# Attention and feed-forward layer on one core: turned sums ahead of the products, high products ahead of low ones, other banks for the fourth row tile

## The chip, the core and the metric

One core of a Trainium2 chip runs the whole layer in one launch. The metric is the device time of the launch in microseconds. Engines: TensorE (PE; PEld is its weight load), VectorE (DVE), ScalarE (ACT), GpSimd (POOL), SyncE (SP, which issues the DMAs).

## The reference

Two sandwich layers on x of 2 x 2048 x 128, float32: x = x + norm(attention(norm(x))), then x = x + norm(ffn(norm(x))).

```python
q = (x @ wq)                      # 8 heads of 128
k_lat, v_lat = x @ wk_down, x @ wv_down      # 2 groups of 32 latents, shared by 4 heads each
k, v = k_lat @ wk_up, v_lat @ wv_up
scores = q @ k.T * 128 ** -0.5, causal;  probs = softmax(scores);  y = (probs @ v) @ wo
h = silu(x @ w1 * s1) * (x @ w2 * s2)        # 128 -> 512
h = gelu(h @ h1 * sh1);  h = gelu(h @ h2 * sh2);  out = h @ w3 * s3     # ternary weights
```

## The kernel before, in words

Three blocks follow each other; at the end of each all engines meet.

**prepare** folds wk_up into wq (`psA`, copied to `q_w`) and wv_up into wo (`psW`, copied to `wo_eff`), then takes the 4096 tokens in eight groups of 512. For a group DVE finds mean and variance (`moments`), POOL the reciprocal deviation, DVE normalises, PE turns and multiplies (`psK`, `psQ`, `psV`), ACT copies the high parts out (`kh`, `qh`, `vp`), DVE takes the low parts (`kl`, `ql`), POOL splits the values in three. SP stores the parts in DRAM, from two alternating sets of buffers: the copy of a group's keys (L458) waits until the stores of the group two before have landed (`stored`). After group 5 (`j == QG + 1`) SP also loads the first head's operands of batch element 0. PE begins only when nine loads are in (`w_loaded`).

**attend** runs eight heads. A head has eight jobs (two batch elements by four groups of 512 queries) and 40 steps, one for each pair of key tiles: 2, 4, 6 and 8 steps for the four jobs of an element. Row maxima are found ahead, from scores with queries as rows (`scores_q`, 80 chunks a head, DVE reduces them), turned by PE (`turn_maxima`) and put by ACT as extra rows into `qs` (`mrow`), so that the second scores (`scores_k`, keys as rows) come out less the maximum. At step p PE does, in this order: two chunks of `scores_q`, `scores_k` of pair p + 3 (`LAG`), `multiply(p)`, then, if the job of pair p - 1 ended with it, `turn_sums`, then maxima to be turned. ACT at step p: `exponentials` of pair p + 3 (two of 0.5 us, or one), maxima rows, and `acc_out` if a job ended with pair p, which waits for `pv_done` and copies the job's sums from `acc` to `acc_sb`. POOL takes from each exponential what bfloat16 drops (`take_rest`, L745); in the last head DVE takes some of them (`on_vector`). `multiply` does per key tile one product with the high half of the exponentials (L1052) and one with the rest (L1054), after waiting for the rest of its pair. `turn_sums` (L1034) turns the 99 x 512 sums; DVE adds their three parts. The jobs alternate between two accumulators.

The last head also runs the first group of the feed-forward's front (`NEXT`).

**finish** takes the eight groups again. Per group PE does eight input products (w1 and w2 for four row tiles `m` of the hidden 512) in `inputs`: banks ring 0 to 3, psY, psO, and for m = 3 ring 2 and ring 3 again, which waits for DVE's second product (`prod_done`). Then `project` of the next group's attention output into psX (L200), two hidden layers of 4 x 4 tiles into ring 0 to 3, and w3. DVE normalises psX (L259) between the remainders `low` (L1273); ACT's Gelu gives `hi` (L1244) and `full` (L1247).

The lines that set the order in attention:

```python
if p < STEPS and (k := pair_at(p + LAG, last)) is not None:
    scores_k(k, h * STEPS + k, h)
if p < STEPS - 1:
    multiply(p, h, turned)
if (job := ended(p - 1)) is not None:
    turn_sums(job, h * JOBS + job)
```

Of the kernel before, what the change touches and what calls it, by code (L numbers as in the profile page):

```python
# [121 lines left out]
def load_qk(sp, A, q_dram, k_dram, h, e):  # L122
# [8 lines left out]
    for n, part in enumerate((0, 1, 0)):  # L131
        sp.dma_start(A["ks"][e][n * LAT:(n + 1) * LAT, :].bitcast(F32),
                     k_dram[part, ds(h // REP * LAT, LAT), tok]).then_inc(A["qk_loaded"][e], 16)

# [152 lines left out]
def prepare(nc, W, A, x, wqT, wkd, wvd, wkuT, wvuT, wo, ffn_w, s1, s2, sh1, sh2, s3,  # L287
            q_dram, k_dram, v_dram):

    with ExitStack() as ctx:  # L290
# [26 lines left out]
        vf = [sb(f"vf{u}", [P, KV, TPG, LAT], F32) for u in range(2)]  # L317
        zeros = sb("zeros", [P, KV, TPG, LAT], F32)
# [26 lines left out]
        d2 = sem("dve_ones")  # L345
# [11 lines left out]
        with nc.Block() as block:  # L357

            @block.sync
            def _(sp):  # L360
# [5 lines left out]
                sp.dma_start(wo_sb[:, :, :], wo.rearrange("(h d) m -> d h m", d=HD)).then_inc(w_loaded, 16)  # L366
                sp.wait_ge(consts, 1)
                for r in range(REP):
                    sp.dma_start(wvu_pad[:, r, r, :], wvuT).then_inc(w_loaded, 16)
# [3 lines left out]
                for j in range(GROUPS):  # L373
                    u = j % 2
                    tok = slice(j * GT, (j + 1) * GT)
                    sp.wait_ge(lo_ready, 3 * (j + 2))
                    for c in range(KV):
                        sp.dma_start(q_dram[0, c * P:(c + 1) * P, tok], qh[u][:, c, :].bitcast(F32))\
                          .then_inc(stored[u], 16)
                    sp.dma_start(k_dram[0, :, tok], kh[u][:, :].bitcast(F32)).then_inc(stored[u], 16)  # L380
                    sp.dma_start(k_dram[1, :, tok], kl[u][:, :].bitcast(F32)).then_inc(stored[u], 16)
                    sp.wait_ge(v_ready, j + 1)
                    sp.dma_start(v_dram[:, :, j * TPG:(j + 1) * TPG, :], vp[u][:, :, :, :]).then_inc(stored[u], 16)
                    if j == QG + 1:
# [8 lines left out]
            def _(pool):  # L393
# [22 lines left out]

                def rstd_of(j, u):
# [23 lines left out]
            def _(act):  # L441
# [3 lines left out]
                act.wait_ge(qw_ready, 2)  # L445
                act.activation(W["wo_eff"][:, :, :], psW[:, :, :], ACT.Copy).then_inc(w_ready, 1)
# [6 lines left out]
                for i in range(GROUPS // 2):  # L453
                    for u in range(2):
# [13 lines left out]
                        act.activation(vp[u][:, :, :, 0:LAT], v, ACT.Copy).then_inc(vf_ready, 1)  # L468

            @block.vector  # L470
            def _(dve):
# [33 lines left out]
                for e in range(BATCH):  # L505
                    dve.memset(A["ks"][e][SROWS:P, :].bitcast(F32), 0.0).then_inc(d2, 1)
                for n in range(2):
                    dve.memset(A["mcols"][n][:, :, :], 0.0).then_inc(d2, 1)
                dve.wait_ge(d2, BATCH + 2)
                for e in range(BATCH):  # L510
                    dve.memset(A["ks"][e][SROWS:SROWS + 2, :].bitcast(F32), 1.0)
                for n in range(2):
                    dve.memset(A["mcols"][n][:, :, SROWS + 1], PSHIFT)
# [23 lines left out]
            def _(pe):  # L537
                pe.wait_ge(w_loaded, 16 * 9)
# [4 lines left out]
                last.then_inc(qw_ready, 1)  # L543
                for c in range(KV):
                    for r in range(REP):
                        last = pe.matmul(psW[:, c, :], wvu_pad[:, r, :, :].rearrange("p a l -> p (a l)"),
                                         wo_sb[:, c * REP + r, :], start=(r == 0), stop=(r == REP - 1))
# [11 lines left out]
                for i in range(GROUPS // 2):  # L559
                    for u in range(2):  # L560
# [16 lines left out]
                        last.then_inc(proj_ready, 1)  # L577

# [98 lines left out]
def attend(nc, W, A, F, ffn_w, q_dram, k_dram, v_dram):  # L677

    with ExitStack() as ctx:
# [34 lines left out]
        y_weighed = sem("y_weighed")  # L714
        y_read = sem("y_read")
# [32 lines left out]
        with nc.Block() as block:  # L748

            @block.sync  # L750
            def _(sp):
# [4 lines left out]

                for u in range(2):
                    sp.wait_ge(A["latents_stored"][u], STORES * 16 * (GROUPS // 2 + 1))
# [22 lines left out]
            def _(pool):  # L781
# [7 lines left out]

                for k in range(LAG):  # L790
                    if not on_vector(k):
                        take_rest(pool, k, rest_pool)
# [626 lines left out]
```

## Time and profile before

| what | value |
|---|---|
| median of 3 runs | 874.18 us (872.26 to 874.19) |
| profiled execution, its own time | 872.7 us |
| its span | 870.8 us |
| PE busy | 821.4 us (94%) |
| POOL busy | 651.0 us (75%) |
| DVE busy | 627.4 us (72%) |
| ACT busy | 550.5 us (63%) |
| mean granted clock of PE | 0.978 |

Times in the rows are microseconds from the start of the span. A timeline row reads: start, length, engine, line, operation, out<-in, shapes; in brackets the idle time of the engine before it and what ended it. Busy PE is modelled from pipelined matmuls: 100% of a window means that no gap shows in it, not that PE is at its peak.

### The profile page before, as it was taken

The page shows a single profiled execution, that of the slowest core. Times are in us where ns is not written, and L with a number is a line of the kernel's source. Part 1 is how long each engine was busy: PE and PEld are TensorE (multiplying, and loading weights), DVE is VectorE, ACT ScalarE, POOL GpSimd, SP SyncE. Part 2 cuts the span into 40 slices and gives each one's busy share as a digit, 9 for nine tenths or more (in the row PEclk, how much of TensorE's full clock was granted, in tenths as well). Part 3 has the DMA queues.
Part 4 walks back from the last instruction along what each step waited for, and adds up shares of the span by engine and source line. Part 5 has one row for each costly group of instructions (what it writes and reads, how often), then busy time and mean ns, then how long its engine had stood idle before and what let it go on. Part 6 is the DMA issues. An engine that isn't in the chain of part 4 may idle for free. (4 is left out here: it accounts for less than half of the span.)

```text
span 870.8 us, 13394 instructions
## 1 busy us (share of the span) xinstructions
PE 821.4 (94%) x4470; PEld 597.4 (69%) x4470; DVE 627.4 (72%) x1702; ACT 550.5 (63%) x1004; POOL 651.0 (75%) x500
## 2 busy tenths in 40 slices
PE   5869999999999999999999999999988999999995
PEld 4436677777767777777776776777656777777764
DVE  7848777777777777677777777777765777877665
ACT  2542666666656666665666666666656787677873
POOL 3541999999999999999999999999972444443332
PEclk9985999999999999999999999999999999999998
DMA  5579230330412303213043040331001011000000
GB/s 152 173 210 311 81 92 24 86 92 1 109 42 51 92 18 92 64 46 92 1 109 78 15 100 27 74 92 49 1 1 49 25 37 37 22 28 1 13 13 26
DMA packets 25206, 57.14 MB, mean 66 GB/s; under 512 B 4656, under 2 KB 13872, under 8 KB 21808
## 3 DMA queue, kind: packets, MB, share of 16 engines
q1 hardware_dynamic: 25136, 56.25, 23.9%
q8 instruction: 38, 0.62, 0.3%
q14 instruction: 32, 0.26, 0.1%
HBM read 37.32 MB, written 14.20 MB: 59 GB/s over the span
## 5 line engine op out<-in xcount | busy, mean ns | idle before, releaser
L745 POOL TENSOR_TENSOR rest<-prob 128x896 f16<-128x896 f32 (+2 forms) x315 | 505.2, 1633 | 51.7 <-ACT prob L846 51.7
L846 ACT ACTIVATE prob<-s_t 128x512 f32<-128x512 f32 (+1 forms) x576 | 302.8, 574 | 185.7 <-PE s_t L1008 96.3
L893 DVE TENSOR_REDUCE mpart<-s_max 128x1 f32<-128x512 f32 x384 | 255.8, 687 | 108.6 <-PE s_max L989 106.7
L989 PE MATMUL s_max<-ks,qs 96*128 96x512 f32 (+3 forms) x640 | 225.4, 435 | 8.1 <-DVEq L881 7.1
L1052 PE MATMUL acc<-prob,vs 128*99 128x512 bf16 (+3 forms) x640 | 223.9, 355 | 6.5 <-DVE rest L745 3.5
L1054 PE MATMUL acc<-rest,vs 128*99 128x512 f16 (+3 forms) x640 | 213.8, 345 | 0.0
L1008 PE MATMUL s_t<-qs,ks 128*128 128x512 f32 (+3 forms) x640 | 192.0, 377 | 0.0
L889 DVE CUSTOM_DVE_ANT_0 s_max<-s_max,mask_q 128x128 f32<-128x128 f32 (+3 forms) x256 | 125.2, 494 | 35.8 <-PE s_max L989 35.7
L989 PEld LDWEIGHTS s_max<-ks,qs 96*128 96x128 f32 x640 | 110.4, 195 | 29.1 <-DMA ks<-k_parts 7.2
L1008 PEld LDWEIGHTS s_t<-qs,ks 128*128 128x128 f32 x640 | 116.9, 191 | 17.0 <-ACT prob L846 0.4
L1052 PEld LDWEIGHTS acc<-prob,vs 128*99 128x99 bf16 x640 | 79.8, 125 | 48.2 <-issue 6.7
L1054 PEld LDWEIGHTS acc<-rest,vs 128*99 128x99 bf16 x640 | 79.5, 124 | 41.3
L1329 PE MATMUL f_ring<-f_hi,ffn_w_hi 128*128 128x512 f32 x256 | 102.5, 400 | 1.8 <-DVE f_lo L1273 1.2
L1332 PE MATMUL f_ring<-f_lo,ffn_w_hi 128*128 128x512 f32 x256 | 100.1, 391 | 0.0
L1199 POOL TENSOR_TENSOR f_lo<-f_full,f_hi 128x512 fp32r<-128x512 f32 x16 | 20.3, 1289 | 67.6 <-ACT f_hi L1228 67.6
L1244 ACT ACTIVATE f_hi<-f_ring,scale_h 128x512 fp32r<-128x512 f32 x64 | 44.3, 692 | 42.0 <-PE f_ring L1332 42.0
L1273 DVE TENSOR_TENSOR f_lo<-f_full,f_hi 128x512 fp32r<-128x512 f32 x80 | 56.0, 716 | 20.2 <-ACT f_full L1247 19.2
L1329 PEld LDWEIGHTS f_ring<-f_hi,ffn_w_hi 128*128 128x128 f32 x256 | 48.1, 188 | 13.7 <-ACT f_hi L1244 2.0
L830 ACT ACTIVATE qs<-acc 32x512 fp32r<-32x512 f16 x64 | 37.8, 590 | 29.3 <-PE acc L1026 27.8
L1332 PEld LDWEIGHTS f_ring<-f_lo,ffn_w_hi 128*128 128x128 f32 x256 | 48.1, 188 | 9.2
L1001 PE MATMUL s_t<-mask_k,identb 128*128 128x128 bf16 x256 | 45.4, 229 | 0.0
L1247 ACT ACTIVATE f_full<-f_ring,scale_h 128x512 f32<-128x512 f32 x64 | 44.1, 690 | 0.0
(147 smaller groups left out, 925.0 us busy)
## 6 DMA issues: line engine op xcount, KB each, us to landing
ks<-k_parts SPq DMA_DIRECT2D x48, 256.0 KB, 6.4
qs<-q_parts SPq DMA_DIRECT2D x46, 256.0 KB, 4.3
vs<-v_parts SPq DMA_DIRECT2D x16, 396.0 KB, 5.4
q_parts<-qh SPq DMA_DIRECT2D x16, 256.0 KB, 2.4
q_parts<-ql SPq DMA_DIRECT2D x2, 2048.0 KB, 14.0
ql<-y_lat SPq DMA_DIRECT2D x8, 512.0 KB, 2.9
ffn_w_raw<-in_ffn_w SPq DMA_DIRECT2D x8, 352.0 KB, 3.0
out<-f_res SPq DMA_DIRECT2D x7, 256.0 KB, 2.3
```

The source lines that it names most:

```text
L745: eng.tensor_tensor(rest[n][:, 0:width], prob[n][:, 0:width], prob[n][:, :].bitcast(BF16)[:, 1::2][:, 0:width], ALU.subtract).then_inc(don ...
L846: act.activation(prob[k % NP_BUF][:, at:at + width], s_t[n % ST_BANKS][:, 0:width], ACT.Exp, scale=ESCALE).then_inc(exp_done, 1)
L889: dve.tensor_tensor_reduce(out=scores, in0=scores, in1=mask_q[:, GT - width:GT], scale=1.0, scalar=LOWEST, op0=ALU.add, op1=ALU.max, accum ...
L893: dve.reduce_max(found, scores, AX.X).then_inc(max_done, 1)
L989: pe.matmul(bank[:, 0:width], qs[e][0:SROWS, q:q + P], ks[e][0:SROWS, c * GT:c * GT + width], start=True, stop=True).then_inc(smax_ready, 1)
L1001: return pe.matmul(bank[:, at:at + P], W["identb"][:, :], mask_k[:, :], start=False, stop=True)
L1008: last = pe.matmul(bank[:, at - base:at - base + width], ks[pair.e][:, kt * P:(kt + 1) * P], qs[pair.e][:, pair.g * GT + q0:(pair.g + 1) * ...
L1052: pe.matmul(acc[pair.job % 2][0:VC, q0:GT], v, high[:, at:at + GT - q0], start=(pair.first and half == 0), stop=False)
L1054: last = pe.matmul(acc[pair.job % 2][0:VC, q0:GT], v, rest[p % NP_BUF][:, at:at + GT - q0], start=False, stop=pair.last and half == 1)
L1273: dve.tensor_tensor(lo[layer % 2][:, m, :], full[:, m, :], hi[layer % 2][:, m, :].bitcast(F32), ALU.subtract).then_inc(lo_dve, 1)
L1329: pe.matmul(bank, wh, high, start=first, stop=False)
L1332: return pe.matmul(bank, wh, low, start=False, stop=last)
```

## The change

In attend: the turned sums of an ended job stand in front of the next step's products; the products with the high halves of both key tiles come first, after a wait for the exponentials alone, then both low ones after the wait for the rest. In finish: the w2 product of the fourth row tile goes to psX, `project` to ring 3, with other waits. In prepare: PE waits for four loads instead of nine, the product for `wo_eff` comes after the last group; memsets move from DVE to POOL, those of the key rows to the start of attend, and PE waits for them before its first `scores_k`; the operands of element 0 are loaded after group 4, and the last two groups are stored at its start.

```diff
+def store_qk(sp, A, q_dram, k_dram, j):
+
+    u, tok = j % 2, slice(j * GT, (j + 1) * GT)
+    stored = A["latents_stored"]
+    for c in range(KV):
+        sp.dma_start(q_dram[0, c * P:(c + 1) * P, tok], A["qh"][u][:, c, :].bitcast(F32)).then_inc(stored[u], 16)
+    sp.dma_start(k_dram[0, :, tok], A["kh"][u][:, :].bitcast(F32)).then_inc(stored[u], 16)
+    sp.dma_start(k_dram[1, :, tok], A["kl"][u][:, :].bitcast(F32)).then_inc(stored[u], 16)
+
+
+def store_v(sp, A, v_dram, j):
+
+    sp.dma_start(v_dram[:, :, j * TPG:(j + 1) * TPG, :], A["vp"][j % 2][:, :, :, :])\
+      .then_inc(A["latents_stored"][j % 2], 16)
@@ prepare, SyncE
-                sp.dma_start(wo_sb[:, :, :], wo.rearrange("(h d) m -> d h m", d=HD)).then_inc(w_loaded, 16)
+                sp.dma_start(wo_sb[:, :, :], wo.rearrange("(h d) m -> d h m", d=HD)).then_inc(wo_loaded, 16)
                 for r in range(REP):
-                    sp.dma_start(wvu_pad[:, r, r, :], wvuT).then_inc(w_loaded, 16)
+                    sp.dma_start(wvu_pad[:, r, r, :], wvuT).then_inc(wo_loaded, 16)
-                for j in range(GROUPS):
+                for j in range(GROUPS - 2):
                     sp.wait_ge(lo_ready, 3 * (j + 2))
...
-                    if j == QG + 1:
+                    if j == QG:
@@ prepare, POOL
+                for n in range(2):
+                    link(pool.memset(A["mcols"][n][:, :, :], 0.0))
+                    pool.memset(A["mcols"][n][:, :, SROWS + 1], PSHIFT)
@@ prepare, ACT, behind q_w
-                act.wait_ge(qw_ready, 2)
-                act.activation(W["wo_eff"][:, :, :], psW[:, :, :], ACT.Copy).then_inc(w_ready, 1)
...
@@ prepare, ACT, behind the last group
+                act.wait_ge(qw_ready, 2)
+                act.activation(W["wo_eff"][:, :, :], psW[:, :, :], ACT.Copy).then_inc(w_ready, 1)
@@ prepare, DVE
-                for e in range(BATCH):
-                    dve.memset(A["ks"][e][SROWS:P, :].bitcast(F32), 0.0).then_inc(d2, 1)
-                for n in range(2):
-                    dve.memset(A["mcols"][n][:, :, :], 0.0).then_inc(d2, 1)
-                dve.wait_ge(d2, BATCH + 2)
-                for e in range(BATCH):
-                    dve.memset(A["ks"][e][SROWS:SROWS + 2, :].bitcast(F32), 1.0)
-                for n in range(2):
-                    dve.memset(A["mcols"][n][:, :, SROWS + 1], PSHIFT)
@@ prepare, PE
-                pe.wait_ge(w_loaded, 16 * 9)
+                pe.wait_ge(w_loaded, 16 * 4)
...
+                pe.wait_ge(wo_loaded, 16 * (1 + REP))
+                for c in range(KV):
+                    for r in range(REP):
+                        last = pe.matmul(psW[:, c, :], wvu_pad[:, r, :, :].rearrange("p a l -> p (a l)"),
+                                         wo_sb[:, c * REP + r, :], start=(r == 0), stop=(r == REP - 1))
+                last.then_inc(qw_ready, 1)
@@ attend, SyncE
+                for j in (GROUPS - 2, GROUPS - 1):
+                    store_qk(sp, A, q_dram, k_dram, j)
+                    store_v(sp, A, v_dram, j)
@@ attend, POOL
+                for e in range(BATCH):
+                    pool.memset(ks[e][SROWS:P, :].bitcast(F32), 0.0).then_inc(ks_cleared, 1)
+                for e in range(BATCH):
+                    pool.wait_ge(ks_cleared, e + 1)
+                    pool.memset(ks[e][SROWS:SROWS + 2, :].bitcast(F32), 1.0).then_inc(ks_set, 1)
@@ attend, PE, multiply
-                    pe.wait_ge(rest_dve if on_vector(number) else rest_pool, rests_before(number) + 1)
+                    pe.wait_ge(exp_done, FREE_ST + units_before(number + 1))
                     high = prob[p % NP_BUF][:, :].bitcast(BF16)[:, 1::2]
                     for half, (kt, q0, at, _) in enumerate(pair.tiles):
                         v = vs[pair.e][:, kt, :]
                         pe.matmul(acc[pair.job % 2][0:VC, q0:GT], v, high[:, at:at + GT - q0],
                                   start=(pair.first and half == 0), stop=False)
+                    pe.wait_ge(rest_dve if on_vector(number) else rest_pool, rests_before(number) + 1)
+                    for half, (kt, q0, at, _) in enumerate(pair.tiles):
+                        v = vs[pair.e][:, kt, :]
                         last = pe.matmul(acc[pair.job % 2][0:VC, q0:GT], v, rest[p % NP_BUF][:, at:at + GT - q0],
                                          start=False, stop=pair.last and half == 1)
@@ attend, PE, body
+                        if (job := ended(p - 1)) is not None:
+                            turn_sums(job, h * JOBS + job)
                         if p < STEPS - 1:
                             multiply(p, h, turned)
-                        if (job := ended(p - 1)) is not None:
-                            turn_sums(job, h * JOBS + job)
@@ attend, PE
+                pe.wait_ge(ks_set, BATCH)
@@ finish
+        inputs[7] = psX
@@ finish, DVE
-                        F.attention_moments(dve, j + 1, psX)
-                        F.attention_normalise(dve, j + 1, psX)
+                        F.attention_moments(dve, j + 1, ring[3])
+                        F.attention_normalise(dve, j + 1, ring[3])
@@ finish, PE
                             if m == 3:
-                                pe.wait_ge(prod_done, MT * j + 2)
+                                pe.wait_ge(silu_done, MT * j + 2)
...
-                            pe.wait_ge(nrm_ready, j + 1)
-                            F.project(pe, j + 1, psX)
+                            pe.wait_ge(prod_done, MT * j + 2)
+                            F.project(pe, j + 1, ring[3])
...
+                            if layer == 1 and j + 1 < GROUPS:
+                                pe.wait_ge(nrm_ready, j + 2)
                             hidden(w, layer, j, 3, range(MT))
```

## Rows read from the trace of the kernel before

**Rows 1.** Windows by stage: busy of PE, PEld, DVE, ACT, POOL, granted clock, DMA

```profile
39.70:43.10 3.40, 3.40 (x8) 1.85 (x9) 2.22 (x11) 1.19 (x2) 1.78 (x3) 0.51 0.59 199
...
65.14:80.70 15.56, 14.75 (x40) 8.87 (x41) 14.48 (x41) 1.55 (x3) 0.00 (x0) 0.50 0.90 260
...
84.10:586.00 501.90, 498.52 (x2923) 358.00 (x2923) 370.12 (x962) 326.72 (x628) 476.79 (x304) 1.00 0.27 66
```

**Rows 2.** Waits of PE in one head, 301.4 to 372.7 us: total, times, longest

```profile
PE acc L1052 <- ACT qs L830: 0.3, 1, 0.3
```

**Rows 3.** Timeline around four ended jobs of that head, ACT and PE

```profile
302.15 0.60 ACT L838 ACTIVATE acc_sb<-acc 99x512 f32<-99x512 f32 x1
302.31 0.39 PE L1052 MATMUL acc<-prob,vs 128*99 128x512 bf16 x1
...
308.96 0.60 ACT L838 ACTIVATE acc_sb<-acc 99x512 f32<-99x512 f32 x1
309.05 0.39 PE L1052 MATMUL acc<-prob,vs 128*99 128x512 bf16 x1
...
319.87 0.60 ACT L838 ACTIVATE acc_sb<-acc 99x512 f32<-99x512 f32 x1
320.19 0.39 PE L1052 MATMUL acc<-prob,vs 128*99 128x512 bf16 x1
...
334.74 0.60 ACT L838 ACTIVATE acc_sb<-acc 99x512 f32<-99x512 f32 x1
334.97 0.40 PE L1052 MATMUL acc<-prob,vs 128*99 128x512 bf16 x1 [0.29 <-ACT qs L830]
```

**Rows 4.** Timeline at the end of attention, the last job's copy

```profile
656.50 0.60 ACT L838 ACTIVATE acc_sb<-acc 99x512 f32<-99x512 f32 x1 [1.06 <-PE acc L1054]
...
657.19 0.36 PE L1034 MATMUL acc<-ident,acc_sb 99*128 99x99 f32 x2
```

**Rows 5.** Waits of PE in the last head, 586 to 661 us

```profile
PE acc L1052 <- DVE rest L745: 3.5, 3, 1.9
```

**Rows 6.** Start of the projections: issue and landing of the fourth weight load, PE

```profile
3.74 0.43 SPq L365 DMA_DIRECT2D wvd_sb<-in_wvd  x1
...
9.30 3.62 PE L541 MATMUL psA<-wku,y_lat 128*128 128x32 f32 x16 [9.30 <-DMA wvu_pad<-in_wvuT]
...
16.61 0.63 PE L555 MATMUL psT<-ident,y_lat 128*128 128x128 f32 x4 [0.36 <-DVE y_lat L500]
...
wvd_sb<-in_wvd SPq DMA_DIRECT2D x1, 32.0 KB, 3.6
```

**Rows 7.** End of the projections: windows of loads and stores, then the timeline

```profile
55.80:64.40 8.60, 2.25 (x12) 1.39 (x10) 1.88 (x3) 2.10 (x5) 3.42 (x5) 0.76 0.99 231
64.40:70.00 5.60, 4.30 (x14) 2.96 (x14) 3.95 (x14) 0.59 (x1) 0.00 (x0) 0.50 0.96 350
...
47.57 0.54 SPq L383 DMA_DIRECT2D v_parts<-vp  x1
...
54.36 1.01 SPq L126 DMA_DIRECT2D qs<-q_parts  x2
...
57.35 0.59 ACT L458 ACTIVATE kh<-psK 64x512 fp32r<-64x512 f32 x1 [2.36 <-DMA v_parts<-vp]
...
61.06 0.66 POOL L438 TENSOR_TENSOR vp<-vf,vp 128x256 bf16<-128x256 f32 x1
...
63.55 0.60 SPq L383 DMA_DIRECT2D v_parts<-vp  x1
65.14 1.09 PE L989 MATMUL s_max<-ks,qs 96*128 96x128 f32 x3 [7.10 <-DVEq L881]
```

**Rows 8.** One group of the feed-forward, PE's input products and DVE

```profile
714.02 0.39 PE L1332 MATMUL f_psO<-ql,ffn_w_hi 128*128 128x512 f32 x1
714.65 0.50 PE L1329 MATMUL f_ring<-ql,ffn_w_hi 128*128 128x512 f32 x1 [0.25 <-DVE f_full L1280]
...
722.70 0.69 DVE L1273 TENSOR_TENSOR f_lo<-f_full,f_hi 128x512 fp32r<-128x512 f32 x1 [0.21 <-ACT f_full L1247]
```

More of the change, by code:

```diff
@@ L317, in prepare @@
         vf = [sb(f"vf{u}", [P, KV, TPG, LAT], F32) for u in range(2)]
+        A["qh"], A["kh"], A["kl"], A["vp"] = qh, kh, kl, vp
         zeros = sb("zeros", [P, KV, TPG, LAT], F32)
@@ L344, in prepare @@
         d1 = sem("dve_chain")
-        d2 = sem("dve_ones")
+        wo_loaded = sem("wo_loaded")
         p1 = sem("pool_chain")
@@ L372, in _ @@
                     sp.dma_start(W[n][:, :], s).then_inc(ffn_loaded, 16)
-                for j in range(GROUPS):
-                    u = j % 2
-                    tok = slice(j * GT, (j + 1) * GT)
+                for j in range(GROUPS - 2):
                     sp.wait_ge(lo_ready, 3 * (j + 2))
[L377 to L381, printed above, removed]
+                    store_qk(sp, A, q_dram, k_dram, j)
                     sp.wait_ge(v_ready, j + 1)
-                    sp.dma_start(v_dram[:, :, j * TPG:(j + 1) * TPG, :], vp[u][:, :, :, :]).then_inc(stored[u], 16)
-                    if j == QG + 1:
+                    store_v(sp, A, v_dram, j)
+                    if j == QG:
                         for u in range(2):
@@ L542, in _ @@
                                      start=True, stop=True)
[L543 to L547, printed above, removed]
                 last.then_inc(qw_ready, 1)
@@ L714, in attend @@
         y_weighed = sem("y_weighed")
+        ks_cleared, ks_set = sem("ks_cleared"), sem("ks_set")
         y_read = sem("y_read")
@@ L754, in load_w @@
                       .then_inc(w_loaded, 16)
+                for j in (GROUPS - 2, GROUPS - 1):
+                    store_qk(sp, A, q_dram, k_dram, j)
+                    store_v(sp, A, v_dram, j)
                 for u in range(2):
```

## The prediction

> **What bounds the kernel now.** I read the windows by stage first [rows 1]. There are three stages: the projections to about 65 us, attention to 658, and the feed-forward to the end. In the long window from 84.1 to 586 us TensorE (PE) is busy for 498.52 of 501.90 us at a granted clock of 1.00; GpSimd (POOL) comes next with 476.79, VectorE (DVE) and ScalarE (ACT) have a quarter or more to spare. The waits of one head, 71.3 us long, say the same: the only wait of a PE matmul in it is 0.3 us [rows 2]. So in attention every gap put into PE's stream goes to the end undiminished, and nothing that merely speeds another engine gains anything. The reader should keep PE's order in mind: it runs its stream in order, so a wait in front of one thing holds everything behind it.
>
> The second view is the timeline around the end of a job [rows 3]. After a job's last product ACT copies the sums out of PSUM (0.60 us), but that copy stands in ACT's queue behind the exponentials of two steps on. PE meanwhile does the next two score chunks, the scores of the step three ahead and then that step's four products; only then it turns the sums. The products are what hides the copy: in all four pairs of rows PE starts the first product before the copy has ended.
>
> **The turned sums moved in front of the products.** The wait for the copy now stands where the first product stood. The copy ends at 302.75, 309.56, 320.47 and 335.34; PE would be there at 302.31, 309.05, 320.19 and 334.97 [rows 3]. So it would wait 0.44, 0.51, 0.28 and 0.37 us. The second four jobs repeat the first (338, 345 and 355 us: 0.44, 0.51, 0.28), but for the eighth, whose sums are turned after the last step, at a place that the edit leaves alone. Together 2.83 us a head. Neither side of this difference depends on the edit: the copy follows the exponentials, which follow the scores that PE issues in the step before, and PE's way from there to the wait is unchanged.
>
> To this comes the waking. The one row in which PE waits for such a copy with nothing of its own left shows 656.50 + 0.60 = 657.10 to the first turn at 657.19, so 0.09 us [rows 4]. It is the only such row and I take it: 7 x 0.09 = 0.63 us a head; bounds 0 and 0.15. The turns themselves cost the same in both places. Sum: 8 x (2.83 + 0.63) = 27.7 us. Queued behind the wait are all products, the scores after them, and so ACT, DVE and POOL; they have room and give nothing back. The sums come to DVE about 0.4 us earlier, which nobody waits for.
>
> **High products first.** The values' remainders come from POOL, and only the two low products need them now. In the seven heads in which PE hardly waits for them this is worth nothing. In the last head PE waits three times, 3.5 us in all, for a remainder taken on DVE [rows 5]. Each time the two high products (about 0.45 us) can run in the wait: 1.2 us gained. The last head's waits will also swallow part of the 3.46 us added in it, I take a third: another 1.2. Together -2.4. Loading the same values four times as before costs nothing new. Whether a high product behind a high one starts sooner or later than behind a low one no row shows; high to low is 0.23 us and low to high 0.22, so over 320 steps I bound it by -3 and +3 and take 0.
>
> **The projections.** PE started at 9.30 us because it waited for all nine loads, the last a piece of the padded value weights; now it waits for four, the last issued at 3.74 and landing 3.6 us later, at 7.3 [rows 6]. DVE's memsets are gone, so the first normalised rows wait only for x. The first turn stood at 16.61, behind 7 us of weight products; now only the first half, 3.62 us, stands ahead, plus the copy of q_w, about 11.5: 5.1 us earlier. From group 2 on DVE also needs the rest of x, which is loaded behind the weights and may hold it a little: bounds are half and all of the 5.1, and I take 4.8, near the upper one, since nothing else on DVE is in the way. The second half of the weight products, under 3.7 us, moves into PE's idle stretch of 7.10 us after the last group [rows 7].
>
> The end of this stage gives part of it back. The loads of the first batch element are issued one group earlier, ahead of the stores of group 5, and the copy of group 7's keys waits until those have landed (it waited 2.36 us already, to 57.35 [rows 7]). These loads kept the DMA engines full for 8.6 us at 231 GB/s, from 55.8 to 64.4, having been issued from 54.36 on; two groups' stores took 5.6 us at 350 GB/s, so 2.8 for one [rows 7]. On the old time scale they are now issued when group 4's last store is, at 47.57 + 0.54 = 48.1, which is 6.3 earlier: they fill 49.5 to 58.1, group 5's stores follow to 60.9. The key copy comes at 61.0 instead of 57.35, and POOL's last instruction, which ended at 61.72, at 65.4. SyncE no longer holds the block, since groups 6 and 7 are stored in the next one; its last issue ended at 64.15 and attention began 1.0 us later, at 65.14. So now it begins at 66.4: 1.2 later, less 4.8 = **-3.6 us**. Bounds: -7.2 if the stores are not held behind the loads, +1 if the start gains least and the loads run slower.
>
> Costed at nothing: the four memsets of the key rows, now on POOL before its first remainder, and PE's wait for them. POOL has no instruction at all between 65.14 and 80.70 [rows 1]; each could take over 3 us. The stores of groups 6 and 7 and the second element's loads behind them have that same stretch and more, as the second element is scored some 12 chunks after it. The memsets of mcols stand on POOL before it is needed. Without that cover a memset would add its full length ahead of the scores.
>
> **The fourth row tile's banks.** PE waited 0.25 us before the last pair of input products and, with the weight load laid bare, stood 0.63 from the one before instead of 0.23 [rows 8]; a little later another 0.1. That is 0.5 us a group, at six of eight groups. But DVE's remainder of the first hidden tile starts at 722.70 after DVE stood idle for 0.21 us, so what is ahead of it, the normalisation, ends at 722.49: only 0.21 us of the 0.5 gets through, as that chain goes on over DVE to the next turn. 6 x 0.21 = **-1.3 us**; bounds -4 and +1. The new wait for the normalisation is met at 722.49; PE comes to it only in the last quarter of the first hidden layer, and I cost it at nothing; if it were late, it would take the 1 us of the upper bound.
>
> **Sum** against the profiled execution's own 872.7 us: +27.7 - 2.4 - 3.6 - 1.3 = +20.4, so 893.1. The median of the runs shown, 874.2, is 1.5 above the profiled one; I forecast 894.6.
>
> **Rivals.**
> *The wait is met after all (0.07, about 868).* The place is the copy's place in ACT's queue. It decides from the point where the copy ends 0.3 to 0.5 us earlier against PE than in rows 3, for instance if PE's other gaps grow. Then there remain -1.2 (last head), -3.6 and -1.3: 874.2 - 6.1 = 868.1. For it: ACT is busy 65% only. Against it: ACT stands behind work that PE itself releases.
> *Half of it is absorbed (0.08, about 881).* If POOL, at 95% of the window, rather than PE sets the pace in part of the steps, PE's gaps are partly filled by waits that vanish: 894.6 - 13.9. Against it stands the 0.3 us of rows 2.
> *The clock falls (0.02, about 960).* After its idle stretch of 7.10 us PE ran at 0.50, and once before, from 39.70, 3.40 us at 0.51 [rows 1], the lower level of 1.2 GHz. If each added gap did that, a stretch like it loses about half its length, 1.7 us; over some 40 of 55 gaps that is 65 us. Against it: the gaps that the long window has, as the 0.3 us of rows 2, left its clock at 1.00 [rows 1]. The Trainium skill's page "TensorE: Matmul & The Clock Gate", section "A second HAM failure mode: psum-queue depth-cycling", describes short idles between groups of matmuls that make the clock swing; by that rule the time would be this rival's.
> *The waits are longer (0.04, above 902)*, if the projections also lose by the stores behind the loads.
> The forecast itself holds 0.79.
>
> A measurement of this kernel can tell about 0.3% from no change, 2.6 us. The range reaches from half absorbed, 881, to the sum with its upper bounds partly taken, 902. Faster 0.07 (the first rival), within 0.3% 0.02, slower 0.91.
>
> **What would show it.** In the profile after: a new row among the waits, PE's turn of the sums waiting for ACT's copy, some 55 times, 0.3 to 0.6 us each, 25 to 28 us in all, and a head of 74.8 us instead of 71.3. Attention's first score at about 62. PE's first matmul at 7.3, its first turn at 11.5; the key copy of group 7 waiting some 6 us for a store. In the feed-forward a group of 24.6 us instead of 24.84 and no wait before the last input pair. If heads keep 71.3 us, the main step is wrong; if they come out longer than 76, the waking was mis-sized.

## The result and the profile after

The changed kernel takes 890.85 us (median of four runs, 889.85 to 893.32); the kernel before took 873.87 beside it on the same chip. The ratio is 1.0216, 95% interval 1.0184 to 1.0248: **2.2% slower**, by its interval at least 1.8%. The profiled execution took 893.32 us with a span of 891.5; that of before 872.70 with 870.8. The sum of the prediction was made against that execution: +20.4 forecast, +20.6 measured.

The first view is the windows by stage. The window of 501 us inside attention stands against the third row of [rows 1]; its columns are the same.

```profile
84.00:585.00 501.00, 483.45 (x2796) 343.49 (x2794) 354.22 (x923) 311.69 (x598) 457.69 (x290) 1.00 0.26 64
```

PE, busy for all but 3.4 us of such a window before, now stands idle for 17.6 us of it. The other engines fell along with it: nothing took PE's place as the bound, PE waits. Its granted clock is still 1.00. The view of waits over the whole span says for whom (total us, times, longest):

```profile
PEld acc L1051 <- ACT acc_sb L855: 38.5, 56, 1.1
...
PE acc L1051 <- ACT acc_sb L855: 18.9, 49, 0.7
...
PE acc L1074 <- DVE rest L754: 2.1, 2, 1.3
```

L1051 turns the sums, L855 is ACT's copy of them out of PSUM. The page's costliest groups show this as idle time of the group (idle before it and its releaser in the last column). The second row is the weight load of the same products: it comes ahead in PE's stream and waits even longer, but in part beside PE's matmuls, so the time lost lies between the two rows (it is worked out below). In the view of waits the weight load has 56 waits, seven places in each of eight heads; the seven that the matmul's row of 49 leaves out are of 0.14 us each.

```profile
L1051 PE MATMUL acc<-ident,acc_sb 99*128 99x99 f32 x256 | 35.4, 260 | 19.8 <-ACT acc_sb L855 18.9
...
L1051 PEld LDWEIGHTS acc<-ident,acc_sb 99*128 99x128 f32 x256 | 23.9, 141 | 38.8 <-ACT acc_sb L855 38.5
```

The timeline of the first ended job of the fourth head, ACT first, then PE; the first pair of [rows 3] is the same place before:

```profile
311.13 0.60 ACT L855 ACTIVATE acc_sb<-acc 99x512 f32<-99x512 f32 x1
...
311.22 0.23 PE L1018 MATMUL s_t<-mask_k,identb 128*128 128x128 bf16 x1
311.79 0.56 PE L1051 MATMUL acc<-ident,acc_sb 99*128 99x99 f32 x4 [0.34 <-ACT acc_sb L855]
312.19 0.62 PE L1069 MATMUL acc<-prob,vs 128*99 128x512 bf16 x2
312.64 0.59 PE L1074 MATMUL acc<-rest,vs 128*99 128x512 f16 x2
```

The copy ends at 311.73; the first turn starts 0.06 later. Then come two high products (L1069) and two low ones (L1074), as the diff says. The four products, the first of which started beside the copy in [rows 3], now stand behind it.

By stages, from the first matmul of each (us):

```
stage                               before    after    difference
start to attention's first score     65.14    64.36       -0.8
first score to feed-forward         595.40   620.28      +24.9
feed-forward to the last matmul     202.32   199.09       -3.2
one head (six alike / the last)  71.3 / 74.1  74.5 / 76.6
```

The projections, to be held against [rows 6, 7]. PE and its first turn; then ACT's copy of the last group's keys, SyncE's loads of element 0 and stores of group 5, and the first score:

```profile
7.28 3.62 PE L547 MATMUL psA<-wku,y_lat 128*128 128x32 f32 x16 [7.28 <-DMA wvd_sb<-in_wvd]
11.43 0.87 PE L556 MATMUL psT<-ident,y_lat 128*128 128x128 f32 x3 [0.52 <-issue]
...
44.80 1.00 SPq L126 DMA_DIRECT2D qs<-q_parts  x2
...
48.84 0.90 SPq L141 DMA_DIRECT2D q_parts<-qh  x2
...
50.96 0.60 SPq L148 DMA_DIRECT2D v_parts<-vp  x1
...
59.33 0.59 ACT L471 ACTIVATE kh<-psK 64x512 fp32r<-64x512 f32 x1 [9.10 <-DMA v_parts<-vp]
...
64.36 2.34 PE L1006 MATMUL s_max<-ks,qs 96*128 96x128 f32 x6 [9.23 <-DVEq L898]
```

PE starts at 7.3 and first turns at 11.4, as forecast. The head start is nearly all eaten by one wait of 9.10 us for group 5's stores, which stand behind the loads: the key copy comes at 59.33, later than the 57.35 of before, though everything ahead of it is earlier.

In the feed-forward, the input products of the fourth row tile now follow the third's without a gap, where [rows 8] has 0.63 us between starts:

```profile
714.23 0.40 PE L1354 MATMUL f_psO<-ql,ffn_w_hi 128*128 128x512 f32 x1
714.46 0.40 PE L1351 MATMUL f_ring<-ql,ffn_w_hi 128*128 128x512 f32 x1
714.69 0.40 PE L1354 MATMUL f_ring<-ql,ffn_w_hi 128*128 128x512 f32 x1
714.92 0.40 PE L1351 MATMUL f_psX<-ql,ffn_w_hi 128*128 128x512 f32 x1
```

A group lasts 24.57 us instead of 24.84. But six groups at 0.27 make 1.6 us, and the stage is 3.2 shorter: the rest came from where the prediction did not look (below).

### The profile page after: what moved, and what is told of

Same layout as the page of the kernel before. It is cut to its first block and busy times, and to the rows that moved or that the text cites. A ratio compares the mean times of both kernels' runs of the same rounds, so it can differ in the third digit from the quotient of the medians.

```text
span 891.5 us, 13393 instructions
## 1 busy us (share of the span) xinstructions
PE 827.5 (93%) x4470; PEld 597.5 (67%) x4470; DVE 616.7 (69%) x1694; ACT 550.1 (62%) x1004; POOL 660.9 (74%) x508
## 5 line engine op out<-in xcount | busy, mean ns | idle before, releaser
L754 POOL TENSOR_TENSOR rest<-prob 128x896 f16<-128x896 f32 (+2 forms) x315 | 506.9, 1634 | 64.8 <-ACT prob L863 63.5
L1006 PE MATMUL s_max<-ks,qs 96*128 96x512 f32 (+3 forms) x640 | 231.6, 444 | 10.2 <-DVEq L898 9.2
L1069 PE MATMUL acc<-prob,vs 128*99 128x512 bf16 (+3 forms) x640 | 175.3, 355 | 0.0
L1074 PE MATMUL acc<-rest,vs 128*99 128x512 f16 (+3 forms) x640 | 169.3, 346 | 2.1 <-DVE rest L754 2.1
L1006 PEld LDWEIGHTS s_max<-ks,qs 96*128 96x128 f32 x640 | 114.6, 195 | 38.7 <-issue 9.4
L1074 PEld LDWEIGHTS acc<-rest,vs 128*99 128x99 bf16 x640 | 74.4, 123 | 51.8 <-DVE rest L754 3.4
L1069 PEld LDWEIGHTS acc<-prob,vs 128*99 128x99 bf16 x640 | 70.7, 126 | 23.2 <-issue 0.2
L1221 POOL TENSOR_TENSOR f_lo<-f_full,f_hi 128x512 fp32r<-128x512 f32 x16 | 20.3, 1284 | 66.8 <-ACT f_hi L1250 66.8
L1051 PE MATMUL acc<-ident,acc_sb 99*128 99x99 f32 x256 | 35.4, 260 | 19.8 <-ACT acc_sb L855 18.9
L1051 PEld LDWEIGHTS acc<-ident,acc_sb 99*128 99x128 f32 x256 | 23.9, 141 | 38.8 <-ACT acc_sb L855 38.5
```

Source lines behind the costliest of these rows:

```text
L754: eng.tensor_tensor(rest[n][:, 0:width], prob[n][:, 0:width], prob[n][:, :].bitcast(BF16)[:, 1::2][:, 0:width], ALU.subtract).then_inc(don ...
L1006: pe.matmul(bank[:, 0:width], qs[e][0:SROWS, q:q + P], ks[e][0:SROWS, c * GT:c * GT + width], start=True, stop=True).then_inc(smax_ready, 1)
L1051: last = pe.transpose(turned_sums[job % 2][:, t, 0:VC], acc_sb[job % 2][:, t * P:(t + 1) * P], W["ident"][0:VC, 0:VC])
L1069: pe.matmul(acc[pair.job % 2][0:VC, q0:GT], v, high[:, at:at + GT - q0], start=(pair.first and half == 0), stop=False)
L1074: last = pe.matmul(acc[pair.job % 2][0:VC, q0:GT], v, rest[p % NP_BUF][:, at:at + GT - q0], start=False, stop=pair.last and half == 1)
```

## Experiments

### Each part alone

Four kernels: before with one part of the change each.

Turned sums in front, nothing else:

```diff
-                        if p < STEPS - 1:
-                            multiply(p, h, turned)
                         if (job := ended(p - 1)) is not None:
                             turn_sums(job, h * JOBS + job)
+                        if p < STEPS - 1:
+                            multiply(p, h, turned)
```

> The kernel before with one edit: the turned sums in front of the step's products. Theory (PE waits for ACT's copy): a new row of waits, PE's turn waiting for ACT's copy, some 50 to 56 times, 0.3 to 0.7 us each; a head of 74.5 us instead of 71.3; time 24 to 28 us above before, 1.028 to 1.032. Rival (most of the loss comes from the new order of the products or from the projections): a head of under 72 us and at most 5 us above before.

Measured: ratio 1.0261 (1.0229 to 1.0293), 895.99 us against 872.66. PE waits 20.3 us in 56 waits for L838, the longest 0.7; a head lasts 74.4 us, attention 619.1, which is 23.7 more than before. The time is 23.3 us above before, just under the 24 to 28 expected. **This part alone accounts for the whole slowdown.**

```profile
PE acc L1034 <- ACT acc_sb L838: 20.3, 56, 0.7
```

High products ahead of low ones, nothing else:

```diff
-                    pe.wait_ge(rest_dve if on_vector(number) else rest_pool, rests_before(number) + 1)
+                    pe.wait_ge(exp_done, FREE_ST + units_before(number + 1))
...
+                    pe.wait_ge(rest_dve if on_vector(number) else rest_pool, rests_before(number) + 1)
+                    for half, (kt, q0, at, _) in enumerate(pair.tiles):
+                        v = vs[pair.e][:, kt, :]
```

> The kernel before with one edit: both high products first, behind a wait for the exponentials alone, then both low ones behind the wait for the rest. Theory: seven heads unchanged at 71.3 us; in the last head the waits for DVE's rests shrink by up to 1.2 us; time 0 to 2 us below before, 0.998 to 1.000. Rival (a high product behind a high one is dearer, or the order costs weight loads): heads 0.3 to 0.5 us longer, 3 us above before.

Measured: 0.9985 (0.9963 to 1.0007), no difference in the time that can be told. In the trace a head is 71.1 instead of 71.3 us, where no change was expected outside the last, and the last 73.7 instead of 74.1; attention is 2.2 us shorter.

The projections alone (four loads ahead of PE, memsets on POOL, element 0 loaded one group earlier, the last two groups stored in the next block):

```diff
-                pe.wait_ge(w_loaded, 16 * 9)
+                pe.wait_ge(w_loaded, 16 * 4)
...
-                for j in range(GROUPS):
+                for j in range(GROUPS - 2):
...
-                    if j == QG + 1:
+                    if j == QG:
```

> The kernel before with the edits of the projections alone (four loads waited for, weight product for wo_eff last, memsets on POOL, early load of element 0, last stores in attention). By the prediction's sum: attention's first score 3.6 us earlier than 65.1. By the trace of the changed kernel (a store of group 5 held behind the early loads, the key copy waiting some 9 us for it): first score 0.5 to 1.5 us earlier, time 0.5 to 1.5 us below before, 0.998 to 0.9995. Rival: the memsets on POOL delay the first scores_k, then it comes later than 15.6 us behind the first score.

Measured: 1.0005 (0.9989 to 1.0021). The first score came at 63.1, but the feed-forward lasted 204.3 instead of 202.3 us: five of its groups had a long instruction on VectorE (below) where two had one before. An edit in the first 65 us had moved something 640 us later.

The fourth row tile's banks and the order of its products alone:

```diff
+        inputs[7] = psX
...
-                        F.attention_moments(dve, j + 1, psX)
+                        F.attention_moments(dve, j + 1, ring[3])
```

> The kernel before with the edits of the feed-forward alone (own bank for the fourth row tile's w2 product, project into ring 3). By the prediction: 0.21 us a group, 1.3 us in all. Rival from the trace of the changed kernel, whose feed-forward is 3.2 us shorter: 0.4 to 0.5 us a group, the whole of PE's gap, 3 us below before, 0.9965. Third: nothing, if the 3.2 us there are the spread of single slow DVE instructions between runs; then the groups differ by none but those.

Measured: 0.9946 (0.9925 to 0.9966), 867.31 us: more than three times the forecast -1.3. All groups behind the first last 24.57, none 25.98, the feed-forward 198.2. By their ratios the four parts come to +17.2 us together (+22.8, -1.3, +0.4, -4.7), and the whole change to +18.9 by its ratio, +17.0 by its medians: the parts add up.

### The place of the turned sums, with the rest of the change kept

Turned sums back behind the products:

```diff
-                        if (job := ended(p - 1)) is not None:
-                            turn_sums(job, h * JOBS + job)
                         if p < STEPS - 1:
                             multiply(p, h, turned)
+                        if (job := ended(p - 1)) is not None:
+                            turn_sums(job, h * JOBS + job)
```

> The changed kernel with one thing undone: the turned sums behind the products again. Theory (the wait for the copy is the whole loss): no wait of PE for ACT's copy, a head of 71.1 us, as with the products' order alone; the gains of the three other parts remain, 866 to 869 us, 0.990 to 0.995 of before. Rival (other parts of the change lose too and were covered): 873 us or more.

Measured: 0.9952 (0.9935 to 0.9968), 867.83 us. A head lasts 71.1 us and PE is idle for 2.8 of the 501 us.

Turned sums between the high and the low products (and no longer ahead of them):

```diff
+                    if over is not None:
+                        turn_sums(over, h * JOBS + over)
                     pe.wait_ge(rest_dve if on_vector(number) else rest_pool, rests_before(number) + 1)
...
```

> The changed kernel with the turned sums between the high and the low products. The cover in front of PE's wait for the copy is then two high products, 0.45 us. Theory: the waits of 0.44, 0.51, 0.28 and 0.37 us shrink to 0 to 0.12 us, 0.4 us a head in place of 3.1; a head of 71.5 to 72.0 us; 869 to 875 us. Rival (what costs is the turns' place in PE's stream, between other kinds of matmuls, not the wait): a head stays above 73.5 us.

Measured: 0.9969 (0.9956 to 0.9982). Two high products, 0.45 us, already cover most of the copy (at five of seven places the turn still starts 0.05 us behind its end, so PE comes a little early): a head lasts 71.6 us, 0.4 more than with all four in front, 2.9 less than with none. Thus the loss is a matter of what PE has to do while ACT copies, not of the order as such.

ACT's copy ahead of the exponentials, turned sums in front as in the changed kernel:

```diff
-                        if p == STEPS - 1:
+                        if p < STEPS and ended(p) is not None:
                             acc_out(p, h)
...
-                        if p < STEPS - 1 and ended(p) is not None:
-                            acc_out(p, h)
```

> The changed kernel, turned sums still in front of the products, but ACT copies a job's sums ahead of the exponentials of its step instead of behind them. Theory (the wait is set by the copy's place in ACT's queue): the copy ends 0.3 us earlier against PE, 1.0 us at the fourth job; PE's waits for it fall from some 2.9 to 1 us a head; a head of 72.3 to 73.0 us; 874 to 880 us. Rival: the exponentials, some 1.2 us later at those steps, make POOL's rests late; then PE waits for rests instead and a head stays at 74.5 us or more.

Measured: 1.0280 (1.0263 to 1.0297); a head lasts 74.9 us. The wait for the copy is gone and the time is not. The waits of PE over the span:

```profile
PE s_t L1023 <- ACT prob L863: 19.2, 40, 0.9
...
PE acc L1067 <- ACT qs L847: 3.9, 8, 0.6
```

What was put off in ACT's queue for the copy, an exponential, is what frees the bank for the next scores: PE now waits there, five times a head. One place of it:

```profile
356.90 0.51 PE L1023 MATMUL s_t<-qs,ks 128*128 128x512 f32 x1 [0.65 <-ACT prob L863]
```

So the copy has no better place in ACT's queue, at least not this one. The four products between ACT's copy and the turn are the cover that costs nothing.

### Element 0's loads one group later

With the turned sums back, the loads of element 0 issued after group 5's stores instead of ahead of them:

```diff
-                    if j == QG:
+                    if j == QG + 1:
```

> As the run with the turned sums behind the products, but element 0 is loaded after the stores of group 5 again, not ahead of them. Theory (group 5's stores wait behind the early loads and hold the key copy of group 7): that wait falls from 9.1 to under 3 us, POOL and DVE end the stage 4 us earlier, but the loads land later; attention's first score between 57.5 and 60.5 us instead of 63 to 64.4, 3 us below the run with the early loads. Rival: the first score waits for the keys' load instead, landing 17 us after the first turn of group 6 as before: no gain.

Measured: **0.9897 (0.9877 to 0.9917), 863.53 us, the fastest kernel of this study**, 1% below before.

```profile
50.25 0.54 SPq L148 DMA_DIRECT2D v_parts<-vp  x1
50.91 1.00 SPq L126 DMA_DIRECT2D qs<-q_parts  x2
...
53.92 0.59 ACT L471 ACTIVATE kh<-psK 64x512 fp32r<-64x512 f32 x1 [1.84 <-DMA v_parts<-vp]
...
62.22 2.18 PE L1006 MATMUL s_max<-ks,qs 96*128 96x128 f32 x5 [5.25 <-DMA ks<-k_parts]
```

The key copy waits 1.84 instead of 7.59 us (in the kernel with the turned sums back) and comes at 53.92 instead of 60.03. Attention begins at 62.22 instead of 65.05. What is late next is the keys' load: PE waits the last 5.25 us for it. That stage gained 2.8 of the 6.1 us, and the expected 57.5 to 60.5 us for the first score were missed. Of the 4.5 us between the two profiled executions another 2.3 lie in the first group of the feed-forward (25.95 instead of 28.23 us) and attention gives back 0.7, so the whole difference is not a gain of the later loads.

### Who goes first, VectorE or GpSimd

The groups of 25.98 us have something in common. In the feed-forward VectorE takes the low half of a hidden layer's first tile (L1273 before) at the same moment as POOL adds the next group's attention output to x (L241). The timeline of two groups of the kernel before, the first 24.84 us long, the second 25.98; of the first, VectorE's row is in [rows 8] (start 722.70, 0.69 us):

```profile
722.71 1.83 POOL L241 TENSOR_TENSOR x_all<-x_all,ql 128x512 f32<-128x512 f32 x1
```

```profile
747.54 1.29 POOL L241 TENSOR_TENSOR x_all<-x_all,ql 128x512 f32<-128x512 f32 x1
...
747.55 1.84 DVE L1273 TENSOR_TENSOR f_lo<-f_full,f_hi 128x512 fp32r<-128x512 f32 x1 [0.23 <-ACT f_full L1247]
```

Whoever starts 0.01 us sooner takes its own time (0.69 or 1.29), and the other's duration grows to 1.83: 0.14 us less than the sum of the two, counted from the first start. POOL has room here, VectorE has not. In the changed kernel POOL's addition starts 0.69 us after VectorE's low half (722.60, 0.68 long) and takes 1.28:

```profile
722.76 0.57 POOL L248 TENSOR_TENSOR fr_held_p<-ones 128x1 f32<-128x1 f32 x1 [1.56 <-DVE ql L275]
723.29 1.28 POOL L257 TENSOR_TENSOR x_all<-x_all,ql 128x512 f32<-128x512 f32 x1
```

POOL's tiny instruction ahead of it, 0.19 us before, takes 0.57 here: it ends as VectorE's does, and the addition starts only then. None of the later groups of this kernel has a long low half. (Trainium skill, "SBUF — State Buffer", section "Who interferes with whom": a VectorE instruction with two inputs in SBUF and a GpSimd instruction that reads SBUF contend for a read interface that both share, the lock on it is exclusive, and the order of issue decides who is blocked. The 1.83 beside 0.69 and beside 1.29 agree, but for those 0.14 us.) Two kernels put the theory to the test, both the kernel before with one wait more.

POOL waits until VectorE's low half is done:

```diff
+                        pool.wait_ge(lo_dve, 1 + LOWS_DVE * j + MT // 2 + 1)
```

> The kernel before, with POOL's addition of the group before (L240 to L241) made to wait until VectorE's second low half of the feed-forward input (L1273) is done. Theory A: the 25.98 us groups of the feed-forward are those in which POOL's addition started some 0.01 us before that low half, which then took 1.83 instead of 0.69 us. Then none of the eight groups has a low half of 1.8 us, all that are not first last 24.84 us, and the time is 1.1 to 2.4 us below before (ratio 0.997 to 0.999). Theory B: the long groups come from something else (a slower stretch of memory, weights that come late). Then two or so groups of 25.98 us stay, and the time is within 0.5 us of before.

Measured: 1.0019 (1.0008 to 1.0030). No low half above 0.94 us and no group of 25.98, as theory A says of the cause; but the groups last 25.11, not 24.84, so that its forecast of the time missed.

```profile
722.32 0.69 DVE L1274 TENSOR_TENSOR f_lo<-f_full,f_hi 128x512 fp32r<-128x512 f32 x1 [0.21 <-ACT f_full L1248]
...
724.14 1.53 DVE L1274 TENSOR_TENSOR f_lo<-f_full,f_hi 128x512 fp32r<-128x512 f32 x2
```

```profile
723.09 0.20 POOL L232 TENSOR_TENSOR fr_held_p<-ones 128x1 f32<-128x1 f32 x1 [2.46 <-DVE f_lo L1274]
723.23 1.29 POOL L241 TENSOR_TENSOR x_all<-x_all,ql 128x512 f32<-128x512 f32 x1
```

With the wait the addition ends at 724.52, 2.20 us after the low half began; in the tie that VectorE wins it ends 1.84 after (724.54 against 722.70).
VectorE waits until POOL is at its addition (the signal comes from POOL's tiny instruction ahead of it):

```diff
...
+                            dve.wait_ge(F.adding, j + 2)
```

> The kernel before, with VectorE's second low half of the feed-forward input (L1273) made to wait until POOL's instruction just ahead of its addition (L240) is done, so that POOL's addition has started or starts with it. Theory A (the later starter of the two is held until the other is through): in all of the seven groups that have such an addition the low half takes about 1.8 us and POOL's addition about 1.3 us, each group lasts about 26.0 us, and the time is 5 to 7 us above before (ratio 1.006 to 1.008), 7 to 9 us above the kernel in which VectorE always goes first. Theory B (the length of the low half has another cause): it stays at 0.69 us in five or more groups, they last 24.8 to 24.9 us, and the time is within 1 us of before.

Measured: 1.0079 (1.0062 to 1.0095), 877.17 against 871.12 us. All seven low halves take 1.67 us, POOL's addition 1.30, and every such group behind the first lasts 26.00.

```profile
725.07 1.30 POOL L243 TENSOR_TENSOR x_all<-x_all,ql 128x512 f32<-128x512 f32 x1
...
725.25 1.67 DVE L1277 TENSOR_TENSOR f_lo<-f_full,f_hi 128x512 fp32r<-128x512 f32 x1 [0.41 <-POOL fr_held_p L241]
```

VectorE starts 0.18 us after POOL, and its low half ends at 726.92, 0.55 after POOL's addition has ended (726.37): as if all but 0.14 of its 0.69 us of work were done only then. With VectorE first there is no long low half, with POOL first there is one in every group: theory A stands, theory B falls.

## Why the prediction was right, and where its terms were off

The likeliest case came true: 894.6 forecast, 890.85 measured, inside the range; the mechanism and its place are those of the prediction, though three of its steps missed: what POOL's remainder costs PE in the first seven heads, the length of loads and stores ahead of the last key copy, and that all groups of the feed-forward last as long as the one it read. The profiled executions differ by +20.6 where +20.4 was forecast, but the medians by +17.0, and the close agreement of the former is partly luck: errors cancel. By the stages above attention lost 24.9 us where the two terms in it make 25.3, the projections gained 2.8 us less than forecast and the feed-forward 1.9 more.

**Turned sums, forecast +27.7; shown +23.7 alone, +26.9 on top of the other parts** (620.28 against 593.35 with the turned sums back). The waits were the right ones, and their size too: counted as the prediction counts, from where PE's next matmul could have started to the end of ACT's copy, they are 2.83 us a head forecast, 2.82 measured in the fourth head with this part alone, 2.77 in the changed kernel. The row of waits shows less, 2.54 and 2.36, as it counts idle time from the modelled end of the matmul ahead, and so the 25 to 28 us forecast for that row came out as 18.9. The waking was too dear: 0.054 us from the copy's end to the turn, not 0.09. That makes 3.15 us of waiting a head in the changed kernel, where 3.46 was forecast. That the turns cost the same in both places was a little off: the second turn comes 0.14 behind the first instead of 0.09, for one, and from the matmul ahead of the seven places to the next scores behind them the head grew by 3.39, not 3.15. That is nearly the growth of a head over the kernel with the turned sums back, 74.49 against 71.13. Over the kernel before, a head with this part alone grew by 3.08 only, as the long waits swallow some short ones, told next.

**High products first, forecast -2.4, all in the last head.** Alone the part gave 2.2 us in attention, about the size, but elsewhere: some 0.2 in every head and 0.4 in the last. The step that failed is the one that put it at nothing in the first seven heads. PE does wait there for POOL's remainders, too shortly for the view of waits that the prediction went by. Two places of the kernel before, in the fourth head:

```profile
309.41 1.90 POOL L745 TENSOR_TENSOR rest<-prob 128x1024 f16<-128x1024 f32 x1
311.37 0.43 PE L1052 MATMUL acc<-prob,vs 128*99 128x512 bf16 x1
...
313.12 1.90 POOL L745 TENSOR_TENSOR rest<-prob 128x1024 f16<-128x1024 f32 x1
314.76 0.39 PE L1008 MATMUL s_t<-qs,ks 128*128 128x512 f32 x1
315.07 0.43 PE L1052 MATMUL acc<-prob,vs 128*99 128x512 bf16 x1
```

The remainders end at 311.31 and 315.02, and each time the first product starts 0.05 us later, at the second place 0.31 us behind the scores' matmul instead of the usual 0.23. There are two such places in each head from the second to the seventh and three in the last, also in the traces of the projections' part alone and of the feed-forward's; with the high products first none is left in the second to seventh heads. With the turned sums in front there is none either, in either order of the products: the wait for ACT's copy gives POOL the time. So in the changed kernel the new order had nothing to gain in those heads: 74.49 us there, 74.42 with the turned sums' part alone. This is read from seven traces; no run changes POOL's remainders themselves. The bound set for high behind high (-3 to +3) was not needed: the starts are 0.23 apart in either order.

**Projections, forecast -3.6; shown -0.8.** The start is right (7.3, 11.4; group 7's turn 4.8 us earlier than before), and the memsets on POOL cost nothing, as said: they run from 64.02 to 71.05, and POOL's next instruction starts at 82.31. The step that failed is how long loads and stores together hold the key copy. The prediction's times for it are on the old scale; less the 4.8 us of the head start, the loads were to be issued at 43.3, loads and stores to be through at 56.1 and the copy to come at 56.2, after a wait of some 6 us. The loads were issued at 44.80, loads and stores held the DMA engines 92% busy at 230 GB/s for the 14.4 us to 59.2, where 11.4 were forecast, and the copy came at 59.33 after a wait of 9.10. Between kernels with the same projections the first score varies, from 63.5 to 67.3 us with those of before and from 63.1 to 65.1 with the new ones, so that 2.8 us of error are hardly more than this. But in all five kernels with the early loads that copy waited 7.4 us or more, and 1.84 with the loads issued later, where the first score came at 62.2.

**Feed-forward, forecast -1.3; shown -3.2 in the changed kernel, -4.1 alone.** The term itself was nearly right: 0.21 a group forecast, 0.27 measured, 1.6 in six groups and as much again per group in the last, 1.9 in all. The step that failed came before it: the prediction read one group of 24.84 us and took it for all, while two of the six lasted 25.98. Those two, 2 x 1.14 = 2.3, are what this edit also removes; they are lost to a tie between VectorE and POOL. The changed kernel falls 0.9 short of this, all of it in its first group, which lasts 27.02 us where it lasts 26.11 with this part alone. One such long low half is left there (1.78 us), but whether it is the cause is not shown: with the projections' part alone the first group has one too and lasts 26.01.

**The rivals.** That the wait is met after all fell with the first row of waits. That half is absorbed fell too: POOL's busy share of the long window went down from 95 to 91%, and a head grew by all of its waits and more. That the clock falls: it stayed at 1.00 through 56 waits of up to 0.7 us. (By the Trainium skill's rule of section "A second HAM failure mode: psum-queue depth-cycling", page "TensorE: Matmul & The Clock Gate", short idles could have made it swing; this trace does not show that.)

What stays open: what part of the spread of the projections is memory, and what sets the length of the feed-forward's first group, 25.95 to 28.41 us over the kernels here.

## What to carry to other kernels

Work that must be in an in-order stream somewhere is best placed where it covers another engine's latency. Before moving a consumer ahead of such work, subtract from the view of the trace when its input is ready and when the engine would be there; that difference, times its count, gave the loss here to within a fifth. A view of waits that shows none for an engine is no proof that there are none: starts that always lie 0.05 us behind the same producer's end give short ones away. Moving the producer up in its own queue only helps if what it overtakes is not needed sooner.

Before costing a stage by one period, list all its periods: two lengths among equal groups meant a race for something here, and an edit anywhere ahead can flip it.

Loads issued ahead of stores that free a buffer delay whoever writes that buffer next; ask this of each transfer moved forward.

## What the hardware showed that was not expected

VectorE and POOL, each reading two tensors of 128x512 from SBUF, ran one after the other but for 0.14 us: 0.69 and 1.29 us alone, 1.83 for the one that started second, even by 0.01 us. Which won was set by differences too small to plan for: the four kernels whose feed-forward was that of before had 1, 2, 2 and 5 long low halves in the one execution of each that was profiled, and a group with one was 1.14 us longer, the first group aside.

A turn behind ACT's copy started 0.054 us after its end (0.053 to 0.055 at all 56 places), whatever it had waited. A product behind POOL's remainder started as soon, 0.053 to 0.055 at 15 places of the kernel before.
